# Attention's engine orders rearranged in a fused token, attention and expert kernel

**Profile.** How to read it: one execution, slowest core, us unless ns; L and a number is a source line. 1 busy time by engine, 2 the same in 40 slices (tenths; PEclk the granted TensorE clock), 3 DMA queues, 4 the chain that set the end, 5 groups by cost and what they waited for, 6 DMA issues and landing times.

```text
span 119.3 us, 2759 instructions; the slowest of 8 cores (116.7 to 119.3 us)
## 1 busy us (share of the span) xinstructions
PE 105.2 (88%) x800; PEld 57.7 (48%) x800; DVE 70.8 (59%) x221; ACT 69.2 (58%) x168; POOL 40.0 (34%) x51
## 2 busy tenths in 40 slices
PE   3959987997888798869996999997999999699992
PEld 1428867776786543444643543443434222144371
DVE  1566074086542537968849689961956598465341
ACT  4298666458675575755076776424777675446500
POOL 7441700100101072466206104700480499507500
PEclk9999999999999999985599999999999999999999
DMA  1993089940000000000000000000000000000011
GB/s 30 243 296 160 0 245 197 199 124 0 0 0 5 0 0 0 0 0 8 0 8 3 0 0 0 5 0 3 5 0 0 0 0 0 3 0 5 0 44 44
DMA packets 1758, 4.86 MB, mean 41 GB/s; under 512 B 208, under 2 KB 848, under 8 KB 1616
## 3 DMA queue, kind: packets, MB, share of 16 engines
q1 hardware_dynamic: 1744, 4.69, 15.1%
HBM read 4.43 MB, written 0.26 MB: 39 GB/s over the span
## 4 chain that ended last, share of the span: by engine, by line
PE 60%; DVE 15%; issue 9%; ACT 6%; POOL 3%; DMA 3%; DVEq 1%; ACTq 0%; POOLq 0%
PE PS L369 58%; DMA words_sb<-in_words 3%; DVE pre L1127 2%; ACT hT L812 1%; ACT square L812 1%; DVE mtok L1297 1%; DVE rw L1290 1%; PE PS L645 1%; DVE m L1295 1%; DVE rw L1288 1%; ACT gu L812 1%; POOL rstd_u L1416 1%; POOL rstd_c L1416 1%; DVE rmax L1284 1%; POOL rstd_t L1416 1%
## 5 line engine op out<-in xcount | busy, mean ns | idle before, releaser
L812 ACT ACTIVATE gring<-PS,sm 128x512 f32<-128x512 f32 x36 | 22.9, 684 | 11.7 <-PE PS L369 11.5
L369 PE MATMUL PS<-gring,w_sb 128*64 128x512 f32 x72 | 19.4, 617 | 0.6 <-DVE yacc L1316 0.6
L369 PE MATMUL PS<-idle 128*128 128x128 f16 (+2 forms) x84 | 13.2, 294 | 1.9 <-DVE idle L1051 1.9
L369 PE MATMUL PS<-xs,w_hi 128*128 128x512 f16 x36 | 13.8, 383 | 0.0
L369 PE MATMUL PS<-xs,w_lo 128*128 128x512 f16 x36 | 13.6, 379 | 0.0
L369 PEld LDWEIGHTS PS<-xs,w_hi 128*128 128x128 f16 x36 | 3.5, 96 | 12.5 <-issue 10.2
L369 PEld LDWEIGHTS PS<-idle 128*128 128x128 f16 x84 | 6.7, 103 | 5.5 <-issue 4.3
L1416 POOL TENSOR_TENSOR rstd_u<-ve_u,minus_half 128x1 f32<-128x1 f32 x3 | 1.7, 552 | 22.6 <-ACT square L812 22.6
L1227 DVE TENSOR_TENSOR probs<-PS,decay 128x512 f32<-128x512 f32 x12 | 7.9, 682 | 1.4 <-PE PS L369 1.3
L1465 POOL TENSOR_TENSOR probs<-probs,decay 128x512 f32<-128x512 f32 x4 | 5.1, 1269 | 8.9 <-ACT probs L812 8.9
L369 PE MATMUL PS<-probs,vx 128*32 128x128 f32 x128 | 7.1, 350 | 0.0
(11 more groups left out here) (200 smaller groups left out, 237.2 us busy)
## 6 DMA issues: line engine op xcount, KB each, us to landing
w_raw<-in_w SPq DMA_DIRECT2D x2, 576.0 KB, 9.2
w_sb<-in_w SPq DMA_DIRECT2D x1, 576.0 KB, 12.5
tw<-in_towerw SPq DMA_DIRECT2D x1, 544.0 KB, 6.5
ids_sb<-in_ids SPq DMA_DIRECT2D x1, 512.0 KB, 7.9
wa<-in_attnw SPq DMA_DIRECT2D x1, 470.0 KB, 5.5
words_sb<-in_words SPq DMA_DIRECT2D x1, 320.0 KB, 3.2
tw<-in_towerw SPq DMA_DIRECT2D x1, 256.0 KB, 5.4
sm<-in_small SPq DMA_DIRECT2D x1, 251.5 KB, 3.5
```

What stands on the lines that cost most here:

```text
L369: return nc.tensor.matmul(o, lhsT, rhs, start=start, stop=stop, skip_group_check=True)
L812: return nc.scalar.activation(o, i, f, **kw)
```

**Starting point.**

- time, median of 3: 122.66 us (120.9 to 122.76)
- time of the profiled execution: 120.88 us
- its span, slowest core: 119.3 us (the cores: 116.7 to 119.3)
- TensorE busy: 105.2 us, 88%
- VectorE busy: 70.8 us, 59%
- ScalarE busy: 69.2 us, 58%
- GpSimd busy: 40.0 us, 34%
- chain that ended last: PE 60%, DVE 15%, issue 9%, ACT 6%, POOL 3%

**Computes.**

```python
h = tok_ref(x, ...)                       # a token tower; (32, 256) ids -> (32, 256, 64)
h = h + attn_ref(layernorm(h), ...)
h = h + ffn_ref(layernorm(h), ...)

# attn_ref: linear attention, 8 heads of width 8, chunks of 128 tokens
scores = einsum('bhcd,bhed->bhce', q, k) * mask      # mask: decay, causal
intra = einsum('bhce,bhed->bhcd', scores, v)
inter = einsum('bhcd,bhde->bhce', q * q_dec, S)
S = blk * S + einsum('bhcd,bhce->bhde', k * k_dec, v)
out = (intra + inter) @ w_proj + b_proj

# ffn_ref: 8 experts, top 2 of them, beside a shared one
rw = softmax(x @ Wr); topw, topi = top_k(rw, 2); topw = topw / sum(topw)
mask = sum(one_hot(topi) * topw)
shared = gelu(x @ W1s + b1s) @ W2s + b2s
priv = gelu(x @ W1p + b1p) @ W2p + b2p               # every expert is computed
routed = einsum('bsed,bse->bsd', priv, mask)
return shared + routed
```

**Patch.** Attention of half 0: the scale product (`b_scales`) comes ahead of the correction product, and VectorE makes the inverse ahead of its splits; the first score bank ring has a fifth bank, so five score products come ahead of the first output; the first mask comes ahead of the decayed values; GpSimd masks scores 1 and 4 instead of 1 and 5; and VectorE copies the second half of the outputs, ScalarE the first. Three dummies of 512 columns stand between and behind the outputs, while the one between scores and state goes, as do two of the later 256-column ones. Attention of half 1: one more of the four query and key tiles is split by TensorE and ScalarE in place of VectorE. The residual and its statistics go pair by pair. In the feed-forward part of half 0, GpSimd weighs two expert outputs in place of four (VectorE multiplies the other two in the operation that adds the bias), it starts only once the second normalized half is there, and all its sums come behind the second half's top-2 steps.

```diff
 QK_ORDER = 0, 1, 3, 2
-PE_SPLITS = (3,), (3, 2)
-POOL_MASKS = (1, 5), (2, 4)
...
-OUTPUT_ORDER = ((0, 2, 3, 1), (0, 2, 1, 3)), ((0, 1, 3, 2), (1, 2, 0, 3))
+PE_SPLITS = (3,), (0, 1, 3)
+POOL_MASKS = (1, 4), (2, 4)
+POOL_WEIGHS = 0, 1
...
+OUTPUT_ORDER = ((0, 2, 1, 3), (0, 1, 2, 3)), ((0, 1, 3, 2), (1, 2, 0, 3))
...
         def scale_cols(h):
...
-            return PS[:, x_bank(h), 512 - NN:512]
+            return PS[:, (3, x_bank(1))[h], 512 - NN:512]
...
         def score_ring(h):
-            return (0, 1, 6, 7) if h == 0 else (0, 1)
+            return (0, 1, 6, 7, 3) if h == 0 else (0, 1)
...
             def b_scales(h):
...
                 pe.wait_ge(s("spread_ready"), h + 1)
-                pe.wait_ge(s("ktok_ready"), h + 1)
+                if h == 0:
+                    pe.wait_ge(s("a_h"), 2 * C2)
+                else:
+                    pe.wait_ge(s("ktok_ready"), h + 1)
                 mm(scale_cols(h), spread[:, h, :, :].rearrange("p c k -> p (c k)"), wa[:, W_COL:W_COL + NN]
...
-                        pe.wait_ge(*score_read(0, (6, 7, 4, 5)[u]))
+                        pe.wait_ge(*score_read(0, (7, 3, 5, 6)[u]))
                     w = (W_Q, W_K)[u // 2] + u % 2 * P
...
-            def b_take_high(h):
...
-                for u in PE_SPLITS[h]:
-                    if h == 0:
-                        pe.wait_ge(s("take_high_ready"), 1)
+            def b_take_high(h, us):
...
+                for u in us:
+                    pe.wait_ge(s("take_high_ready"), 2)
                     pe.wait_ge(s(f"qk_high{h}"), QK_ORDER.index(u) + 1)
-                    mm(PS[:, qk_bank(h, u), :], take_high[:, :], qk_hi[:, h, u, :], start=False
+                    mm(PS[:, qk_bank(h, u), :], take_high[:, u // 2, :], qk_hi[:, h, u, :], start=False
                        ).then_inc(s(f"qk_taken{h}"), 1)
...
                     pe.wait_ge(s(f"qk_low{h}"), len(PE_SPLITS[h]))
+                if h == 0 and n == 4:
+                    pe.wait_ge(s("scale_ready"), 1)
                 if n >= len(score_ring(h)):
...
-                    pe.wait_ge(s("qk_ready1"), 1 + i)
+                    pe.wait_ge(s("qk_low1"), 1 + i)
                 else:
...
             b_later_queries(0)
-            b_take_high(0)
+            b_scales(0)
+            b_take_high(0, PE_SPLITS[0])
+            keep_warm(5, 2, 512, True)
             a_transposes(1)
-            b_scales(0)
-            keep_warm(3, 2, 512, True)
-            for n in range(4):
+            for n in range(5):
                 b_scores(0, n)
-            keep_warm(3, 1, 512, True)
+            b_outputs(0, 0, slice(0, 1))
+            b_scores(0, 5)
+            b_scores(0, 6)
             b_state(0)
-            b_scores(0, 4)
-            b_scores(0, 5)
-            b_outputs(0, 0, slice(0, 1))
-            b_scores(0, 6)
             b_outputs(0, 0, slice(1, 2))
             b_scores(0, 7)
+            pe.wait_ge(*score_read(0, 4))
+            keep_warm(3, 1, 512, True)
             b_outputs(0, 0, slice(2, 4))
+            keep_warm(3, 1, 512, True)
             b_outputs(0, 1)
-            b_queries_keys(1, QK_ORDER[:2])
+            keep_warm(3, 1, 512, True)
+            b_queries_keys(1, QK_ORDER[:1])
             b_project(0)
-            b_queries_keys(1, QK_ORDER[2:])
+            b_queries_keys(1, QK_ORDER[1:])
+            b_take_high(1, (0,))
             b_values(1)
-            b_scales(1)
             b_later_queries(1)
+            b_take_high(1, (1,))
             keep_warm(2, 4, 256, True, 256)
             c_transposes(0)
-            b_take_high(1)
-            keep_warm(2, 6, 256, True, 256)
+            b_take_high(1, (3,))
+            keep_warm(2, 4, 256, True, 256)
...
             l1(0, 0)
             c_router(0)
             l1(0, 1)
+            b_scales(1)
             b_scores(1, 0)
             b_scores(1, 1)
-            b_state(1)
...
             before_l1 = {8: [lambda: b_outputs(1, 1)], 10: [lambda: b_project(1)], 14: [lambda: c_transposes(1)],
                          16: [lambda: c_router(1)]}
             before_l2 = {
                 0: [lambda: b_scores(1, 2), lambda: b_scores(1, 3)],
-                1: [lambda: b_scores(1, 4), lambda: b_scores(1, 5)],
+                1: [lambda: b_state(1), lambda: b_scores(1, 4), lambda: b_scores(1, 5)],
                 2: [lambda: b_scores(1, 6), lambda: b_scores(1, 7), lambda: b_outputs(1, 0)],
...
-            def b_low(h):
-                for k, u in enumerate(PE_SPLITS[h]):
+            def b_low(h, us):
+                for u in us:
+                    k = PE_SPLITS[h].index(u)
                     act.wait_ge(s(f"qk_taken{h}"), k + 1)
                     a(qk[:, h, u, :], PS[:, qk_bank(h, u), :], ACT.Copy).then_inc(s(f"qk_low{h}"), 1)
...
+            def b_scale_copy(h):
+                act.wait_ge(s("scale_mm"), h + 1)
+                a(scale_e[:, h, :], scale_cols(h), ACT.Copy).then_inc(s("scale_ready"), 1)
...
             def b_values_copy(h):
-                act.wait_ge(s("scale_mm"), h + 1)
-                a(scale_e[:, h, :], scale_cols(h), ACT.Copy).then_inc(s("scale_ready"), 1)
...
+                act.wait_ge(s("v_mm"), h + 1)
                 act.wait_ge(s("zero_ready"), 3)
...
-            def b_output_copies(h):
+            def b_output_copies(h, ks):
                 act.wait_ge(s("pv_done"), BH * (h + 1))
-                for k in range(2):
+                for k in ks:
                     a(o32[:, h, :].rearrange("p (r b a i) -> p a b r i", r=POS, b=BH, a=2)[:, k],
...
-            a(take_high[:, :], ident, ACT.Copy, scale=sm[:, S_COL + 2:S_COL + 3]).then_inc(s("take_high_ready"), 1)
+            for k in range(2):
+                a(take_high[:, k, :], ident, ACT.Copy, scale=sm[:, S_COL + 1 + k:S_COL + 2 + k]).then_inc(s("take_high_ready"), 1)
             a_squares(0, 0)
...
             a_squares(1, 0)
+            a_squares(1, 1)
             a_high(0, 0)
-            a_squares(1, 1)
             a_high(0, 1)
-            b_high(0, QK_ORDER[:3])
+            b_high(0)
+            b_scale_copy(0)
+            b_low(0, PE_SPLITS[0])
             b_keys_copy(0)
-            b_high(0, QK_ORDER[3:])
-            b_low(0)
             b_values_copy(0)
             b_score_copy(0, 1)
-            b_score_copy(0, 5)
+            b_score_copy(0, 4)
             a_high(1)
...
                 w1_high(k)
-            b_output_copies(0)
+            b_output_copies(0, (0,))
             b_high(1)
+            b_low(1, (0,))
+            c_high(0)
+            b_low(1, (1, 3))
             b_keys_copy(1)
-            b_values_copy(1)
-            c_high(0)
-            b_low(1)
-            between = {3: lambda: b_score_copy(1, 2), 5: lambda: b_score_copy(1, 4), 7: lambda: b_output_copies(1),
+            between = {1: lambda: (b_scale_copy(1), b_values_copy(1)),
+                       3: lambda: b_score_copy(1, 2), 5: lambda: b_score_copy(1, 4), 7: lambda: b_output_copies(1, (0, 1)),
                        9: lambda: c_mask_copy(0), 11: lambda: c_weights_copy(0, 0),
...
             def a_inverse(h):
...
                 key = f"a{h}"
-                stats_merge(key)
                 stats_eps(key)
...
-            def b_residual(h):
+            def b_output_copy(h, k):
+                dve.wait_ge(s("pv_done"), BH * (h + 1))
+                v.tensor_copy(o32[:, h, :].rearrange("p (r b a i) -> p a b r i", r=POS, b=BH, a=2)[:, k],
+                              PS[64 * k:64 * k + 64, B_OUT, 0:BH * CH].rearrange("p (b r i) -> p b r i", b=BH, r=POS)
+                              ).then_inc(s("o_ready"), 1)
...
+            def b_residual(h, cols):
                 dve.wait_ge(s("h_bias"), h + 1)
...
                 dve.wait_ge(s("proj_mm"), h + 1)
-                for c2 in range(C2):
+                for c2 in cols:
                     v.scalar_tensor_tensor(h_res[:, h, c2, :], PS[:, B_OUT, (C2 + c2) * D:(C2 + c2 + 1) * D],
...
-            def c_stats(h):
-                for g in range(2):
-                    dve.wait_ge(s("h2_done"), C2 * h + 2 * g + 2)
-                    stats_sums(f"c{h}", rows(h), PAIRS[g])
-                for g in range(2):
-                    stats_merge(f"c{h}", PAIRS[g])
-                for g in range(2):
-                    stats_eps(f"c{h}", PAIRS[g])
+            def residual_rows(h):
...
+                key = f"c{h}"
+                b_residual(h, PAIRS[0])
+                dve.wait_ge(s("h2_done"), C2 * h + 2)
+                stats_sums(key, rows(h), PAIRS[0])
+                b_residual(h, PAIRS[1][:1])
+                stats_merge(key, PAIRS[0])
+                b_residual(h, PAIRS[1][1:])
+                stats_eps(key, PAIRS[0])
+                dve.wait_ge(s("h2_done"), C2 * h + 4)
+                stats_sums(key, rows(h), PAIRS[1])
+                stats_merge(key, PAIRS[1])
+                stats_eps(key, PAIRS[1])
...
```

(55 more changed lines are left out.)

**Effect.** The edit cost 3.0% of the run time.

The changed kernel takes 124.69 us (median, 124.16 to 124.79), the kernel before 121.78 us beside it: a ratio of 1.0298, with a 95% interval of 1.0257 to 1.0339. It is slower by 3%, where I had forecast faster by over 2%. In one set of experiments some cores of the chip were granted a low clock for long stretches in some executions, with the kernel before too; where I use a run of that set I say which cores or executions are read.

A forecast was written before the change was run, and what follows sets the result against it. The prediction took TensorE as nearly always busy, in short products behind small waits, losing clock in some cores. Gains of 1.0 + 0.4 + 0.4 + 0.9 = 2.7 us took 122.66 to 119.9 us, leaned to 119.6 us, range 117.6 to 121.9 us.

The forecast's parts named there:

- the outputs of the first half would get back their clock: First-half attention outputs: three new 512-column dummies recover half of the 2.0 us that a core keeping its clock is worth, 1.0 us.
- the earlier scales and masks save 0.4 us: First-half attention: earlier scales, mask ahead of decayed values and fifth bank cut the 0.71 us decayed-values wait by 0.4 us.
- the residual in pairs and one split less bring 0.4 us net: Way to feed-forward: two-engine output copies, paired residual, one fewer VectorE split save 0.7 us; added work takes back 0.3 us.
- GpSimd's late sums give 0.9 us of the 3.6 us: Late in the kernel: sums moved behind the second half's top-2 steps save 0.9 us, not the steps' 3.6 us.
- The other side: Outputs waiting on masks lose clock in every core, 2 to 3 us; late sums delay the last fold: 125.3 us, chance 0.09.
- four gains, 2.7 us: Whole kernel: 1.0 us output clock, 0.4 us scales and masks, 0.4 us way to feed-forward, 0.9 us late sums.

**Why the prediction was wrong.**

The main cause of the slower time is a place in TensorE's order that I read in the diff and gave no term: the state products of the second half of attention, four small ones, moved from ahead of the first feed-forward unit's output products to behind them. With the state products alone put back early, the rest of the change kept, the kernel took 119.15 us instead of 124.42 us. VectorE's masked state stands ahead of its next masks, so in a core at full clock VectorE waited 2.66 us for the state, and TensorE then waited 1.53 us for the mask and 0.39 us for a bank. A wait of 1.20 us stood a little earlier; it came from the second half's scales and value copies, which the change moved later as well, and the state products were no longer there to stand in it. The granted clock fell to 0.50 in every core, for up to 13 us. In seven of eight cores it fell first at the wait of 1.20 us, before VectorE's wait for the state was over; in four of these it came back and fell again behind the later wait for a mask (1.38 to 1.53 us), and in the eighth core it fell only there. With the waits left and only filled with dummies the kernel took 120.77 us at full clock. So 3.65 us of the 5.27 us were clock. What the late scales alone cost in time, no run shows.

**That the outputs of the first half would get back their clock, worth 1.0 us.** Right, as far as the runs show it. All eight cores of the changed kernel are granted 1.00 from 48 to 64 us, where three of eight had fallen in the profile before. In the measured time it could not be seen, because a longer low stretch came 10 us later. An estimate comes from the kernel with the state early: in its four executions of 118.67 to 119.98 us the slowest core was on the mean 1.7 us above the full-clock cores (117.55 against 115.82 us), in the kernel before on the same chip 2.6 us (119.64 against 117.07 us). That is about 0.9 us, and some cores still lost clock at the second half's masks.

**That the earlier scales and masks save 0.4 us in the first half.** Right in kind. TensorE's timeline in core 2 has the first query product and the projection of the outputs at these times, first in the kernel before, then in the changed one:

```profile
46.02 0.38 PE L369 MATMUL PS<-xs,wa_hi 128*128 128x512 f16 x1 [0.37 <-DVE xs L1187]
...
58.05 0.68 PE L369 MATMUL PS<-wa,o 64*64 64x64 f32 x16
```

```profile
45.93 0.38 PE L370 MATMUL PS<-xs,wa_hi 128*128 128x512 f16 x1
...
57.35 0.68 PE L370 MATMUL PS<-wa,o 64*64 64x64 f32 x16 [0.17 <-ACT o L820]
```

That is 12.03 us before and 11.42 us after, a gain of 0.61 us, with the copy by two engines in it.

**That the residual in pairs and one split less bring 0.4 us net.** Too high. From the projection to the first feed-forward product it was 6.62 us (58.05 to 64.67 us) and is 6.50 us (57.35 to 63.85 us), a gain of 0.12 us. TensorE still waits there, 0.51 us for the normalized rows and 0.37 us for their low part. And the gain is paid for: the second half's scale product, for which TensorE had waited 0.71 us in this stretch, now stands behind the first feed-forward products, with a wait of 0.43 us. From the projection to the second half's first score products it was 7.93 us (58.05 to 65.98 us) and is 8.44 us (57.35 to 65.79 us), a loss of 0.51 us.

**That GpSimd's late sums give 0.9 us of the 3.6 us by which the top-2 steps were slowed.** Right. The step that took 1.14 us takes 0.19 us (VectorE's timeline, core 3 of the changed kernel):

```profile
97.41 0.19 DVE L1314 TENSOR_TENSOR rw<-rw,rtop 128x32 f32<-128x32 f32 x1
```

From the same unit's products to the last addition it was 27.84 us in core 2 of the kernel before (86.90 to 114.74 us) and is 27.04 us in core 3 of the changed one (90.39 to 117.43 us): 0.80 us. TensorE no longer waits for the mask's transpose or the bank behind it. The 3.6 us were an estimate that no row gives: from the first slowed step to the bias addition behind the last, VectorE needed 6.33 us in core 2 before (93.15 to 99.48 us) and 2.00 us in core 3 after (96.71 to 98.71 us), 4.33 us less, of which only the 0.80 us reached the end. The step took six times as long while GpSimd worked on tiles of 128x512: in these steps its weighing and its sums. The Trainium skill states on its page SBUF — State Buffer, in the section Who interferes with whom, that a VectorE instruction with two SBUF inputs contends with a GpSimd instruction that reads SBUF. By that rule the steps are short once GpSimd stands still, and the trace agrees: 1.14 us beside GpSimd's work, 0.19 us without it. Not only steps with two inputs were slow: a cast with one input took 1.04 us beside the sums and 0.18 us without them.

**The other side: a low clock in every core, for 125.3 us, with a chance of 0.09.** A low clock in every core came true and the time is near (124.69 us), but by luck: I had put it at the first half's outputs and at the last fold, and neither of them did it. The failing step is the sum itself: it has four gains, 2.7 us, and no term for what the second half gave up, which the early state alone shows to be 5.27 us (124.42 to 119.15 us). The diff moves its scales, its value copies and its state all later, and the rows to ask were VectorE's: what stands behind the masked state in its order, and is it needed by TensorE?

**Once that is removed, the change gains, though less than forecast.** With the state early, the kernel was 1.7% faster than the kernel before (0.9831, 0.9774 to 0.9888); its cores at a mean clock of 0.999 and above had spans of 115.9 us on the mean, where those of the kernel before had 117.1 us on the same chip, 1.2 us more. I had forecast 119.6 us from 122.66 us, a ratio of 0.975 (the sum itself gives 119.96 us, where I wrote 119.9). The gain is smaller than the forecast in part because some of its cores still lose the clock once (two in its profile, to 0.985 on the mean), and in part because the late scales are still in it: from the second half's first score products to the second unit's products TensorE needs 5.79 us, where it needed 4.58 us before.

**What to carry to other kernels.**

When one engine's work is moved later to make room, look at the other engines' fixed orders: whatever stands behind the consumer of that work moves too, and if the first engine needs any of it, the move comes back as a wait. A wait of a few microseconds in total, in the middle of small products, can cost more than its length when the clock then falls: here the clock cost 3.65 us, and the waits of 1.20, 0.22, 1.53 and 0.39 us add up to 3.34 us. The wait behind which the clock first falls need not be the one that the main cause makes, so look at each core's clock beside its waits, in order of time. Before judging a set of reorderings by its time, fill the new waits with dummies once; it tells at once what is clock and what is order.

**What the runs showed of the hardware.**

- The same waits did not cost every core its clock. In the kernel before with only the state products moved late, cores 4 to 7 all had waits of 1.53 and 0.39 us; core 5 kept a clock of 1.00 behind them, and the three others fell to 0.50 for about 3 us. (Their spans of 122.0 to 124.2 us, against 119.2 us in core 5, hold an earlier low stretch too.) The Trainium skill describes on its page TensorE: Matmul & The Clock Gate, in the section HAM oscillation — how this bites in real kernels, a kernel whose short groups of products between waits are throttled again and again. The trace agrees in kind: in core 0 of the changed kernel the granted clock was 0.50 from 70 to 72 us, behind the wait of 1.19 us, 1.00 from 73 to 76 us, and 0.50 again from 77 to 79 us, behind the wait of 1.53 us. In core 1 it stayed at 0.50 from 69 to 80 us, and with the waits filled it was 1.00 from 66 to 84 us in all cores.
- At half clock a unit's four output products of 512 columns took 1.98 us instead of 1.08 us, so the waits that VectorE has for TensorE grow as well: 2.66 us for the state in core 3, at full clock, and 4.85 us in core 2, at half.
- Eleven dummies of 512 columns in the waits, 1.24 and 1.47 us long, cost nothing that can be seen: the next real products came 5.05 us apart with them and 5.04 us without.
